# Cross-attention and FFN in one kernel: second-part products moved behind, two key items computed already turned, the last down item left whole

## The chip, the cores and the metric

The kernel runs on the 8 cores of one Trainium2 chip. Each core takes one of the 8 batch elements (128 rows of x and of the context) and all weights. The time is the device time of the slowest core in microseconds (us). PE is TensorE, DVE is VectorE, ACT is ScalarE, POOL is GpSimd, SP is SyncE, which issues the DMAs here.

## What is computed

For one batch element, with D = 512, 32 heads of 128, INTER = 1376:

```python
xn  = layernorm(x)
q   = rmsnorm(xn) * ln_weight @ w_q.T;  k = ctx @ w_k.T;  v = ctx @ w_v.T      # 512 -> 4096 each
s   = softmax(where(mask, q k^T + position_bias, -inf)) per head
x   = x + xn + (s v) @ w_out.T                                                 # 4096 -> 512
h   = silu(xn2 @ Wg.T * ag) * (xn2 @ Wu.T * au),   xn2 = layernorm(x)          # 512 -> 1376
out = x + (h @ Wd.T) * ad                                                      # 1376 -> 512
```

All inputs are float32.

## The kernel before, in words

The work is cut into 41 items: q, k, v and o (output projection) for each of 8 groups of 4 heads, then gate g, up u and down d for three blocks of FFN columns (512, 512 and 384 wide: 1376 padded to 1408). Each item has 1 MB of weights (0.75 MB in the last blocks). `SLOTS` (line 29) is the order of the items on PE, with the small steps that stand ahead of each: "turn" (PE transposes q and k of a group), "scores", "turn_probs" (PE transposes the probabilities), "values", "turn_x", "turn_hidden".

The products are made in three parts. ACT copies the weights to a reduced-precision tile w_hi (`make_hi`, L332), DVE makes the rest w_lo = raw - w_hi (`make_lo`, L454; for d items L451, which also multiplies by au), and the activations are split in the same way. PE then runs `parted_products`: for each of 4 chunks x_hi*w_hi (L621) and x_hi*w_lo (L622), and behind them four times x_lo*w_hi (L628): 12 matmuls 128x512. Before each chunk it waits for `lo_ready`. k0, v0 and k1 (`WHOLE`) are not split: PE multiplies them in full float32 (L650), which shows as two records a matmul.

Weights come by DMA from SP's queue (`load`, L247 and L251) into a ring `raw` of 8 items; the load of item i waits until DVE has made w_lo of item i - 8. The first six items come in four DMAs each. w_hi and w_lo are rings of 5 items. ag comes behind o7's weights (L268), ad behind everything (L271).

ACT and DVE work in program order. `SLOTS` gives the fixed steps: on ACT the copies of projections out of PSUM (`take_projection`, L345), of the turned q and k (L351, L355), the exponentials (L362) and at_hi (L371); on DVE the masking and maximum (L462, L464), the normalisation (L468, L470), the copy of the turned probabilities pt (`take_probs`, L478) and at_lo (L483). In the gaps between them each makes as many pieces of w_hi or w_lo as the hand-written lists `HI_FILL` and `LO_FILL` say, one number per gap. An item has two pieces, the first six and the d items four (d2 three).

q and k of a group go PE -> PSUM -> ACT copy (L345) -> PE transposes (`turn`, L702) -> ACT copy to qT, kT -> scores (L712). POOL adds the mask to the bias tiles (L298). Behind o7 DVE forms y and the normalised rows (L543, L548), PE turns them (`turn_x`, L688), ACT loads the Silu table (L413) and makes xT_hi (L417), and PE starts g0.

At the end d2's products go in two column parts (384 and 128) into two banks, and for each part DVE multiplies by ad (L604) and adds y (L606); two DMAs write the result.

Of the kernel before, what the change touches and what calls it, by code (L numbers as in the profile page):

```python
# [5 lines left out]
S, D, H, DH = 128, 512, 32, 128  # L6
# [7 lines left out]
FFP = FC * P  # L14
FB = [(c, min(c + DC, FC)) for c in range(0, FC, DC)]
EPS = 1e-5
# [5 lines left out]
WARM_UP = 8  # L22
FIRST = 6
FIRST_LOADS = 4
FIRST_GROUPS = 2
# [20 lines left out]
PROJECTIONS = [item for item in ITEMS if item[0] in "kqv"]  # L46

WHOLE = {("k", 0), ("v", 0), ("k", 1)}
# [4 lines left out]
def chunk_width(item):  # L53

    kind, n = item
    return (FB[n][1] - FB[n][0]) * P if kind in "gu" else D


def chunks_of(item):

    kind, n = item
    return FB[n][1] - FB[n][0] if kind == "d" else DC

# [14 lines left out]
def made_by(item, piece):  # L78
# [4 lines left out]
HI_FILL = [0, 0, 0, 6, 2, 3, 0, 3, 0, 3, 1, 1, 0, 2, 0, 2, 2, 0, 3, 0, 3, 1, 0, 2, 2, 0, 2, 4, 0, 0, 0, 4, 1, 2, 1, 4, 0,  # L83
           0, 3, 0, 3, 1, 0, 0, 3, 0, 0, 2, 2, 3, 5, 5, 1, 1, 2, 2, 0]
LO_FILL = [0, 0, 6, 6, 2, 2, 0, 3, 0, 2, 1, 3, 0, 3, 2, 4, 0, 2, 2, 2, 2, 0, 4, 4, 1, 2, 4, 0, 3, 1, 0, 3, 0, 1, 0, 2, 1,
           4, 3, 0, 2, 1, 1, 1, 1, 5, 1]


def program(nc, x, ctxt, bias, wq_first, wk_first, wv_first, wq, wk, wv, wo, wgu, wgu_last, wd, wd_last, ag, ad, out):
# [8 lines left out]
    with ctx:  # L98
# [49 lines left out]

        ag_sb = sb("ag_sb", [P, FFP])
        ad_sb = kT  # L150
        gated = [flat(b) for b in bm[0:2]]
# [16 lines left out]
        pool_init = sem("pool_init")  # L168
        act_warm = sem("act_warm")
# [8 lines left out]
        x_turned, x_hi, x_lo = sem("x_turned"), sem("x_hi"), sem("x_lo")  # L178
        y_ready = sem("y_ready")
        mask_ready = sem("mask_ready")  # L180
# [7 lines left out]
        hid_turned, hT_hi, hT_lo = sem("hid_turned"), sem("hT_hi"), sem("hT_lo")  # L188
        scaled, result_ready, out_sent = sem("scaled"), sem("result_ready"), sem("out_sent")
# [18 lines left out]
        def part_of(ring, item, piece):  # L208
            width, chunks = chunk_width(item), pieces(item)[piece]
            return ring_place(ring, item)[:, chunks.start * width:chunks.stop * width]  # L210

        def chunk_of(ring, item, c, cols):
            start = c * chunk_width(item)
            return ring_place(ring, item)[:, start + cols.start:start + cols.stop]
# [4 lines left out]

        def loaded(i):  # L220

            return 16 * len(range(i, FIRST - 1, -RAW))

        @block.sync
        def _(sp):
# [9 lines left out]
            def load(i):  # L235
# [14 lines left out]
                width = chunk_width(item) * chunks_of(item)  # L250
                sp.dma_start(raw[i % RAW][:, 0:width], source(item)).then_inc(w_in[i % RAW], 16)  # L251
# [9 lines left out]
            for i in range(1, len(ITEMS)):  # L261
                load(i)
                kind, n = ITEMS[i]
                bias_after = {("v", 1): 0, ("v", 2): 1, ("v", G - 1): G - 1, **{("k", g + 1): g for g in range(2, G - 1)}}
                if (kind, n) in bias_after:
                    load_bias(bias_after[kind, n])
                if (kind, n) == ("o", G - 1):
                    sp.dma_start(ag_sb[:, :], ag.rearrange("(o n) -> o n", o=1).broadcast_to([P, FFP]))\  # L268
                        .then_inc(ag_in, 16)
            sp.wait_ge(scores_done, G)  # L270
            sp.dma_start(ad_sb[:, :], ad.rearrange("(o n) -> o n", o=1).broadcast_to([P, D])).then_inc(ad_in, 16)  # L271
# [6 lines left out]
        def _(pool):  # L278
# [36 lines left out]
            rsqrt(small[:, 0:1], small[:, 6:7], 1.0 / D, EPS * D * D).then_inc(scale_ready, 1)  # L315

        @block.scalar
        def _(act):
            act.wait_ge(pool_init, 3)
            act.activation(warm[:, :], minus_half[:, :], ACT.Exp).then_inc(act_warm, 1)  # L320

            def make_hi(item, piece):

                i = INDEX[item]
                if i < FIRST:
                    act.wait_ge(first_in[i][piece], 16)
                else:
                    act.wait_ge(w_in[i % RAW], loaded(i))
                if PLACE[item] >= SPLIT:
                    act.wait_ge(item_done, done(PARTED[PLACE[item] - SPLIT]))  # L330
                block = FB[item[1]][0] + piece if item[0] == "d" else 0
                act.activation(part_of(w_hi, item, piece), part_of(raw, item, piece), ACT.Copy,  # L332
                               scale=au_sb[:, block:block + 1] if item[0] == "d" else 1.0).then_inc(hi_ready, 1)

            def take_projection(kind, g):
                n = PROJECTIONS.index((kind, g))
                act.wait_ge(item_done, done((kind, g)))
                if kind == "q" and g >= 1:
                    act.wait_ge(turned, 2 * g)
                if kind == "k" and g >= 2:  # L340
                    act.wait_ge(turned, 2 * (g - 1))
# [5 lines left out]
            def take_turned_q(g):  # L347
                act.wait_ge(turned, 2 * g + 1)
# [4 lines left out]
            def take_turned_k(g):  # L353
                act.wait_ge(turned, 2 * g + 2)
                act.activation(kT[:, :], TURN[1][:, :], ACT.Copy).then_inc(kT_ready, 1)  # L355

            def exponentials(g):
# [6 lines left out]
                ins.then_inc(exp_done, 1)  # L364

# [19 lines left out]
            for before, item in SLOTS[:ATTENTION]:  # L385
                for what, g in before:
                    if what == "turn_x":
                        act.wait_ge(x_turned, 1)
# [6 lines left out]
                    elif what == "turn":  # L395
                        take_turned_q(g)
                        take_turned_k(g)
                        fill()
                    elif what == "values":
                        if g == G - 1:  # L400
                            source, heads = turned_probs(g)[1]
                            act.wait_ge(probs_turned, G + 1)
                            act.activation(columns(pt, heads), columns(source, heads), ACT.Copy).then_inc(last_pt_ready, 1)
                        take_values(g)
                        fill()
# [3 lines left out]
                if item in PROJECTIONS:  # L409
                    take_projection(*item)  # L410
                    fill()
# [33 lines left out]
        def _(dve):  # L445
            def make_lo(item, piece):

                dve.wait_ge(hi_ready, made_by(item, piece))
                if item[0] == "d":
                    block = FB[item[1]][0] + piece  # L450
                    dve.scalar_tensor_tensor(part_of(w_lo, item, piece), part_of(raw, item, piece), au_sb[:, block:block + 1],  # L451
# [54 lines left out]
            for before, item in SLOTS[:ATTENTION]:  # L506
# [14 lines left out]
                for what, g in before:  # L521
                    if what == "turn_x":
                        dve.wait_ge(x_hi, 1)
# [5 lines left out]
                    elif what == "turn_probs":  # L529
# [27 lines left out]
            def gate(n):  # L557
# [4 lines left out]
                if n >= 2:  # L562
                    dve.wait_ge(hid_ready, n - 1)
                dve.tensor_tensor(gated[n % 2][:, 0:width], GATE[n][:, 0:width],
                                  ag_sb[:, FB[n][0] * P:FB[n][1] * P], ALU.mult).then_inc(gated_ready, 1)
# [16 lines left out]
            for before, (kind, n) in SLOTS[ATTENTION:]:  # L582
                for what, block in before:
                    if what == "turn_hidden":
# [16 lines left out]
            for part, (dst, span) in enumerate(LAST_DOWN):  # L601
                cols = slice(span.start, span.stop)
                dve.wait_ge(item_done, done(ITEMS[-1]) + part)
                dve.tensor_tensor(result[:, cols], dst[:, 0:len(span)], ad_sb[:, cols], ALU.mult).then_inc(scaled, 1)  # L604
                dve.wait_ge(scaled, part + 2)
                dve.tensor_tensor(result[:, cols], result[:, cols], y[:, cols], ALU.add).then_inc(result_ready, 1)  # L606

        @block.tensor
        def _(pe):
            def parted_products(item, dst, stationary, start=True, stop=True, cols=None, wait_hi=None, wait_lo=None, between=None):  # L610
# [3 lines left out]
                ranges = pieces(item)  # L614
                for c in chunks:
                    for piece, of in enumerate(ranges):
                        if c == of.start:
                            pe.wait_ge(lo_ready, made_by(item, piece))
                    if wait_hi:
                        wait_hi(c)  # L620
                    pe.matmul(dst, stationary[0][:, c, :], chunk_of(w_hi, item, c, cols), start=start and c == 0, stop=False)  # L621
                    pe.matmul(dst, stationary[0][:, c, :], chunk_of(w_lo, item, c, cols), start=False, stop=False)  # L622
                if between:
                    between()
                for c in chunks:
                    if wait_lo:
                        wait_lo(c)
                    mm = pe.matmul(dst, stationary[1][:, c, :], chunk_of(w_hi, item, c, cols), start=False,  # L628
                                   stop=stop and c == chunks[-1])
# [9 lines left out]
            def project(kind, g):  # L639
                item = (kind, g)  # L640
                at_bank = PROJECTIONS.index(item)
# [16 lines left out]

            def out_projection(g):
                halves = len(value_parts(g))  # L660
                parted_products(("o", g), O_BANK[:, :], at[g % 2], start=g == 0, stop=g == G - 1,
# [3 lines left out]
            def gate_or_up(kind, n):  # L665
# [3 lines left out]
                parted_products(item, (GATE if kind == "g" else UP)[n][:, 0:chunk_width(item)], xT,  # L669
# [3 lines left out]
            def down(n):  # L673
                item = ("d", n)
                waits = {"wait_hi": halves_of(hT_hi, n, 1), "wait_lo": halves_of(hT_lo, n, 1)}
# [16 lines left out]
            def turn(g):  # L692
                pe.wait_ge(projected, max(PROJECTIONS.index(("q", g)), PROJECTIONS.index(("k", g))) + 1)
# [5 lines left out]
                for n, kind in enumerate("qk"):  # L699
                    for h in range(HG):  # L700
# [36 lines left out]
            def turn_hidden(n):  # L737
# [3 lines left out]
                for c in range(FB[n][1] - FB[n][0]):  # L741
                    cols = slice(c * S, (c + 1) * S)
                    mm = pe.transpose(TURN[n % 2][:, cols], hid[n % 2][:, cols], ident[:, :])  # L743
# [86 lines left out]
```

## Time and profile before

| | us |
|---|---|
| three runs | 164.65, 165.9, 179.04 (median 165.9) |
| the profiled execution | 166.0 |
| its span, slowest core (0) | 164.2 (the others 161.5 to 163.1) |
| PE busy on core 0 | 150.8 (92%) |
| DVE busy | 135.2 (82%) |
| ACT busy | 122.6 (75%) |
| moved by DMA | 46.24 MB, 282 GB/s over the span |

Time is the whole device time of an execution; the span runs from the first to the last instruction of a core. PEclk is the granted clock of TensorE, 1.00 for 2.4 GHz; a mean between 0.5 and 1 mixes stretches at 1.2 and at 2.4 GHz. Busy times of one engine are sums over its instructions, in which neighbours can overlap by some tens of ns; a matmul's record is longer than the distance to the next one, so PE's pace is read from start to start. "idle before" in brackets is the time for which the engine stood still, with what released it.

### The profile page before, as it was taken

To read this page: it belongs to the slowest core of one execution; us is meant where nothing else is said; L and a number is where in the kernel's file an instruction comes from. 1 tells how busy PE (TensorE), PEld (TensorE's weight loads), DVE (VectorE), ACT (ScalarE), POOL (GpSimd) and SP (SyncE) were. 2 spreads that over 40 slices of the span, in tenths; PEclk is the share of its full clock that TensorE was granted. 3 is DMA by queue.
4 is the path that set the end of the run, shared out by engine and by line. 5 is a ranking of instruction groups with operands and counts; after the bars stand their busy time and mean duration, and the time that the engine had idled before them with its cause. 6 is when DMAs were issued, how large, how long until landed. Compare 5 with 4: busy or idle time off the path is not lost.

```text
span 164.2 us, 2215 instructions; the slowest of 8 cores (161.5 to 164.2 us)
## 1 busy us (share of the span) xinstructions
PE 150.8 (92%) x745; PEld 120.1 (73%) x745; DVE 135.2 (82%) x168; ACT 122.6 (75%) x220; POOL 18.1 (11%) x24
## 2 busy tenths in 40 slices
PE   6859996999979999999999999998997959999992
PEld 6415355788858888888888888786885737889881
DVE  0121785989999999899999999999995969969983
ACT  3112789769989998989799889889869796876600
POOL 1013003003040003041003002220000005000000
PEclk9999999999999999999999999999999995999998
DMA  5999999999999999999999999999999999600001
GB/s 146 222 295 344 331 332 356 341 264 326 321 341 327 341 342 343 322 363 327 343 346 334 343 347 335 343 313 290 257 329 349 328 349 355 239 7 4 0 2 64
DMA packets 10523, 46.24 MB, mean 282 GB/s; under 512 B 1168, under 2 KB 1424, under 8 KB 6416
## 3 DMA queue, kind: packets, MB, share of 16 engines
q1 hardware_dynamic: 10512, 46.10, 85.5%
q8 instruction: 6, 0.10, 0.2%
q14 instruction: 5, 0.04, 0.1%
HBM read 45.83 MB, written 0.26 MB: 281 GB/s over the span
## 4 chain that ended last, share of the span: by engine, by line
DMA 28%; DVE 28%; PE 24%; SPq 11%; ACT 4%; issue 3%; ACTq 0%; DVEq 0%
DVE w_lo L454 19%; DMA raw<-in_wgu 15%; DMA raw<-in_wo 13%; SPq L247 8%; PE bank L621 7%; PE bank L622 7%; PE bank L628 7%; DVE pr L470 2%; ACT w_hi L332 2%; DVE negmax L464 2%; DVE sc L462 1%; DVE at_lo L483 1%; SPq L251 1%; ACT L413 1%; PE bank L743 1%
## 5 line engine op out<-in xcount | busy, mean ns | idle before, releaser
L454 DVE TENSOR_TENSOR w_lo<-raw,w_hi 128x1024 fp32r<-128x1024 f32 (+2 forms) x76 | 87.6, 1195 | 4.3 <-ACT w_hi L332 4.0
L332 ACT ACTIVATE w_hi<-raw 128x1024 fp32r<-128x1024 f32 (+2 forms) x76 | 71.4, 976 | 11.7 <-DMA raw<-in_wo 2.4
L621 PE MATMUL bank<-w_hi,cT_hi 128*128 128x512 f32 (+2 forms) x62 | 24.5, 398 | 0.4 <-DVE w_lo L454 0.3
L621 PE MATMUL bank<-w_hi,xT_hi 128*128 128x512 f32 (+1 forms) x56 | 23.4, 417 | 0.5 <-ACT xT_hi L417 0.5
L622 PE MATMUL bank<-w_lo,cT_hi 128*128 128x512 f32 (+2 forms) x62 | 23.7, 384 | 0.0
L622 PE MATMUL bank<-w_lo,xT_hi 128*128 128x512 f32 (+1 forms) x56 | 22.2, 397 | 0.0
L298 POOL TENSOR_TENSOR bias<-bias,maskadd 128x512 f32<-128x512 f32 x8 | 12.8, 1600 | 80.9 <-DMA bias<-in_bias 80.9
L628 PE MATMUL bank<-w_hi,cT_lo 128*128 128x512 f32 (+2 forms) x62 | 16.2, 382 | 0.0
L628 PE MATMUL bank<-w_hi,xT_lo 128*128 128x512 f32 (+1 forms) x56 | 15.1, 393 | 0.0
L621 PE MATMUL bank<-w_hi,at_hi 128*128 128x512 f32 x36 | 14.7, 408 | 0.2 <-ACT at_hi L371 0.2
L621 PEld LDWEIGHTS bank<-w_hi,xT_hi 128*128 128x128 f32 x56 | 10.8, 193 | 4.7 <-issue 1.8
L621 PEld LDWEIGHTS bank<-w_hi,cT_hi 128*128 128x128 f32 x62 | 11.7, 188 | 3.3 <-DVE w_lo L454 1.2
L622 PE MATMUL bank<-w_lo,at_hi 128*128 128x512 f32 x36 | 14.1, 391 | 0.0
L650 PE MATMUL bank<-raw,ctx_raw 128*128 128x512 f32 x24 | 11.7, 616 | 2.2 <-DMA raw<-in_wv_first 1.7
L362 ACT ACTIVATE pr<-sc,negmax 128x128 f32<-128x128 f32 x32 | 12.4, 389 | 1.0 <-DVE negmax L464 0.9
L628 PEld LDWEIGHTS bank<-w_hi,cT_lo 128*128 128x128 f32 x62 | 11.5, 188 | 2.3
L622 PEld LDWEIGHTS bank<-w_lo,cT_hi 128*128 128x128 f32 x62 | 11.7, 188 | 1.9
L628 PEld LDWEIGHTS bank<-w_hi,xT_lo 128*128 128x128 f32 x56 | 10.9, 197 | 2.2
L622 PEld LDWEIGHTS bank<-w_lo,xT_hi 128*128 128x128 f32 x56 | 10.9, 194 | 1.6
L650 PEld LDWEIGHTS bank<-raw,ctx_raw 128*128 128x128 f32 x24 | 4.4, 201 | 8.2 <-issue 4.8
L712 PE MATMUL bank<-kT,qT 128*128 128x128 f32 x64 | 8.7, 279 | 1.3 <-ACT kT L355 1.1
L628 PE MATMUL bank<-w_hi,at_lo 128*128 128x512 f32 x36 | 9.8, 393 | 0.0
(79 smaller groups left out, 194.0 us busy)
## 6 DMA issues: line engine op xcount, KB each, us to landing
raw<-in_wo SPq DMA_DIRECT2D x8, 1024.0 KB, 21.5
raw<-in_wq SPq DMA_DIRECT2D x6, 1024.0 KB, 21.9
raw<-in_wk SPq DMA_DIRECT2D x6, 1024.0 KB, 21.2
raw<-in_wv SPq DMA_DIRECT2D x6, 1024.0 KB, 21.9
raw<-in_wgu SPq DMA_DIRECT2D x4, 1024.0 KB, 25.2
raw<-in_wk_first SPq DMA_DIRECT2D x8, 256.0 KB, 7.2
raw<-in_wv_first SPq DMA_DIRECT2D x8, 256.0 KB, 8.8
raw<-in_wq_first SPq DMA_DIRECT2D x8, 256.0 KB, 9.7
```

The lines of the kernel that those rows point to most:

```text
L247: sp.dma_start(raw[i % RAW][:, part * width:(part + 1) * width], {"q": wq_first, "k": wk_first, "v": wv_first}[kind][n, part]).then_inc(fi ...
L298: pool.tensor_tensor(bm[g % BIAS][:, :, :], bm[g % BIAS][:, :, :], maskadd[:, :, :].broadcast_to([P, HG, S]), ALU.add).then_inc(bm_ready, 1)
L332: act.activation(part_of(w_hi, item, piece), part_of(raw, item, piece), ACT.Copy, scale=au_sb[:, block:block + 1] if item[0] == "d" else 1 ...
L362: ins = act.activation(pr[:, h, :], sc[:, h, :], ACT.Exp, bias=negmax[:, h:h + 1], scale=1.0, accum_out=rowsum[:, h:h + 1])
L454: dve.tensor_tensor(part_of(w_lo, item, piece), part_of(raw, item, piece), part_of(w_hi, item, piece), ALU.subtract).then_inc(lo_ready, 1)
L464: dve.tensor_reduce(negmax[:, :], sc[:, :, :], AX.X, ALU.max, negate=True).then_inc(max_ready, 1)
L470: dve.scalar_tensor_tensor(pr[:, :, :], pr[:, :, :], some[:, 0:1], rinv[:, :, :].broadcast_to([P, HG, S]), ALU.mult, ALU.mult).then_inc(pr ...
L621: pe.matmul(dst, stationary[0][:, c, :], chunk_of(w_hi, item, c, cols), start=start and c == 0, stop=False)
L622: pe.matmul(dst, stationary[0][:, c, :], chunk_of(w_lo, item, c, cols), start=False, stop=False)
L628: mm = pe.matmul(dst, stationary[1][:, c, :], chunk_of(w_hi, item, c, cols), start=False, stop=stop and c == chunks[-1])
L650: mm = pe.matmul(dst, ctx_raw[:, c, :], chunk_of(raw, item, c, range(GW)), start=c == 0, stop=c == DC - 1)
L712: mm = pe.matmul(S_BANK[:, cols], qT[:, cols], kT[:, cols], start=True, stop=True)
```

## The change

- `parted_products` runs x_hi*w_hi and x_lo*w_hi for each chunk first, waiting for `hi_ready` only, and the x_hi*w_lo products last (two chunks behind for items among the first six). The o items and g0 keep the old order (`fresh=True`).
- k0 and k1 (`TURNED`) are computed by `turned_products`: the weights are the stationary operand and the context moves, so that the result is already transposed in the bank `TURN[1]`. A product with a row of zeros opens the bank, 16 float32 products of 128x128 follow. Their copies by L345 and their transposes in `turn` are gone; kT of group 0 is copied right behind k0.
- The copy of the turned probabilities moves from DVE to ACT for groups 0 to 6 (`PROBS_BY_ACT`), at "turn_probs" in ACT's order; group 7's first half stays on DVE.
- The padding of the FFN columns is gone: the last g and u are 352 wide instead of 384, the last row chunk of d2 has 96 rows, and its weights come by a DMA of their own (`wd_end`).
- d2 joins `WHOLE`: no w_hi and w_lo; ACT makes the turned hidden values times au in three copies, POOL multiplies d2's three weight chunks by ad, and PE multiplies in full float32, again in the column parts 384 and 128. DVE only adds y at the end. ad is loaded ahead of d2.
- `HI_FILL` and `LO_FILL` are new lists. In ACT's order this puts, for instance, q1's first piece ahead of the copies of q0 and v1; both pieces of v2 ahead of qT and kT of group 1; the exponentials of group 1 behind both pieces of o0; those of group 7 ahead of g0's pieces; and u0 and g1's first piece, instead of g1 and u1's first piece, as the last ones ahead of the Silu table. `SLOTS` is unchanged.

The diff, cut to its core:

```diff
+PROBS_BY_ACT = range(0, G - 1)
...
+FIRST_BEHIND = 2
...
-WHOLE = {("k", 0), ("v", 0), ("k", 1)}
+
+WHOLE = {("k", 0), ("v", 0), ("k", 1), ("d", 2)}
+
+TURNED = {("k", 0), ("k", 1)}
+PROJECTIONS = [item for item in ITEMS if item[0] in "kqv" and item not in TURNED]
+
+ROWS = [(kind, g) for g in range(G) for kind in "qk" if (kind, g) not in TURNED]
...
-    return (FB[n][1] - FB[n][0]) * P if kind in "gu" else D
+    return min(FB[n][1] * P, FF) - FB[n][0] * P if kind in "gu" else D
...
-HI_FILL = [0, 0, 0, 6, 2, 3, 0, 3, 0, 3, 1, 1, 0, 2, 0, 2, 2, 0, 3, 0, 3, 1, 0, 2, 2, 0, 2, 4, 0, 0, 0, 4, 1, 2, 1, 4, 0,
-           0, 3, 0, 3, 1, 0, 0, 3, 0, 0, 2, 2, 3, 5, 5, 1, 1, 2, 2, 0]
-LO_FILL = [0, 0, 6, 6, 2, 2, 0, 3, 0, 2, 1, 3, 0, 3, 2, 4, 0, 2, 2, 2, 2, 0, 4, 4, 1, 2, 4, 0, 3, 1, 0, 3, 0, 1, 0, 2, 1,
-           4, 3, 0, 2, 1, 1, 1, 1, 5, 1]
-
-
-def program(nc, x, ctxt, bias, wq_first, wk_first, wv_first, wq, wk, wv, wo, wgu, wgu_last, wd, wd_last, ag, ad, out):
+HI_FILL = [0, 0, 0, 9, 0, 1, 4, 0, 2, 0, 2, 0, 0, 2, 1, 0, 2, 1, 0, 3, 0, 2, 3, 0, 0, 1, 3, 0, 2, 0, 3, 0, 0, 0, 3, 0, 2,
+           2, 0, 3, 1, 0, 2, 1, 1, 2, 0, 2, 0, 1, 1, 0, 0, 2, 2, 3, 4, 5, 2, 0, 0, 4, 0]
+LO_FILL = [0, 0, 6, 5, 3, 2, 2, 0, 2, 4, 0, 2, 7, 0, 2, 4, 1, 2, 6, 0, 3, 4, 2, 3, 2, 0, 1, 1, 2, 1, 3, 2, 2, 2, 1, 0, 0,
+           3, 4]
...
+                if item == ("d", len(FB) - 1):
+                    width -= D
+                    sp.dma_start(raw[i % RAW][0:LAST_ROWS, width:width + D], wd_end).then_inc(w_in[i % RAW], 16)
...
+                if i == len(ITEMS) - 1:
+                    sp.wait_ge(scores_done, G)
+                    sp.dma_start(ad_sb[:, :], ad.rearrange("(o n) -> o n", o=1).broadcast_to([P, D])).then_inc(ad_in, 16)
...
+            last = ITEMS[-1]
+            pool.wait_ge(ad_in, 16)
+            pool.wait_ge(w_in[INDEX[last] % RAW], loaded(INDEX[last]))
+            for c in range(chunks_of(last)):
+                weights = chunk_of(raw, last, c, range(D))
+                pool.tensor_tensor(weights, weights, ad_sb[0:rows_of(last, c), :], ALU.mult).then_inc(ad_scaled, 1)
...
+            def take_probs(g):
+
+                source, heads = turned_probs(g)[-1]
+                act.wait_ge(probs_turned, g + len(turned_probs(g)))
+                if 1 <= g < G - 1:
+                    act.wait_ge(pv_done, g)
+                act.activation(columns(pt, heads), columns(source, heads), ACT.Copy)\
+                    .then_inc(pt_ready if g < G - 1 else last_pt_ready, 1)
...
+                    elif what == "turn_probs" and g in PROBS_BY_ACT:
+                        take_probs(g)
                         fill()
...
+                if ("d", n) in WHOLE:
+                    for c in blocks:
+                        rows, block = rows_of(("d", n), c), FB[n][0] + c
+                        act.activation(hT_whole[n][0:rows, c, :], TURN[n % 2][0:rows, c * S:(c + 1) * S], ACT.Copy,
+                                       scale=au_sb[0:rows, block:block + 1]).then_inc(hT_made, 1)
...
-                dve.tensor_tensor(result[:, cols], dst[:, 0:len(span)], ad_sb[:, cols], ALU.mult).then_inc(scaled, 1)
-                dve.wait_ge(scaled, part + 2)
-                dve.tensor_tensor(result[:, cols], result[:, cols], y[:, cols], ALU.add).then_inc(result_ready, 1)
+                dve.tensor_tensor(result[:, cols], dst[:, 0:len(span)], y[:, cols], ALU.add).then_inc(result_ready, 1)
...
+                if fresh:
+                    for c in chunks:
+                        wait_weights(lo_ready, c)
+                        if wait_hi:
+                            wait_hi(c)
+                        product(0, w_hi, c, first=start and c == chunks[0])
+                        product(0, w_lo, c)
+                    if between:
+                        between()
+                    for c in chunks:
+                        if wait_lo:
+                            wait_lo(c)
+                        mm = product(1, w_hi, c, last=stop and c == chunks[-1])
+                else:
+                    behind = FIRST_BEHIND if INDEX[item] < FIRST else len(chunks)
+                    for c in range(chunks[0], chunks[-1] + 1 + behind):
+                        if c in chunks:
+                            wait_weights(hi_ready, c)
+                            if wait_hi:
+                                wait_hi(c)
+                            product(0, w_hi, c, first=start and c == chunks[0])
+                            if wait_lo:
+                                wait_lo(c)
+                            product(1, w_hi, c)
+                        if c - behind in chunks:
+                            wait_weights(lo_ready, c - behind)
+                            mm = product(0, w_lo, c - behind, last=stop and c - behind == chunks[-1])
...
+            def turned_products(item):
+
+                kind, g = item
+                dst = TURN["qk".index(kind)]
+                if kind == "q":
+                    pe.wait_ge(x_whole, 1)
+                else:
+                    pe.wait_ge(ctx_in, 16)
+                if g >= 1:
+                    pe.wait_ge(qT_ready if kind == "q" else kT_ready, g)
+                pe.wait_ge(zeros_set, 1)
+                pe.matmul(dst[:, :], zeros[:, 0:P], zeros[:, :], start=True, stop=False)
+                for c in range(DC):
+                    moving = x_turned_whole[:, c * S:(c + 1) * S] if kind == "q" else ctx_raw[:, c, :]
+                    if INDEX[item] < FIRST:
+                        if c % (DC // FIRST_LOADS) == 0:
+                            pe.wait_ge(first_in[INDEX[item]][c * FIRST_LOADS // DC], 16)
+                    elif c == 0:
+                        pe.wait_ge(w_in[INDEX[item] % RAW], loaded(INDEX[item]))
+                    for h in range(HG):
+                        mm = pe.matmul(dst[:, h * S:(h + 1) * S], chunk_of(raw, item, c, range(h * DH, (h + 1) * DH)), moving,
+                                       start=False, stop=c == DC - 1 and h == HG - 1)
+                mm.then_inc(item_done, 1)
...
+                if item in WHOLE:
+                    pe.wait_ge(w_in[INDEX[item] % RAW], loaded(INDEX[item]))
+                    for dst, cols in [(DOWN, range(D))] if n < len(FB) - 1 else LAST_DOWN:
+                        for c in range(chunks_of(item)):
+                            rows = rows_of(item, c)
+                            pe.wait_ge(hT_made, sum(chunks_of(("d", b)) for b in range(n) if ("d", b) in WHOLE) + c + 1)
+                            if n == len(FB) - 1:
+                                pe.wait_ge(ad_scaled, c + 1)
+                            mm = pe.matmul(dst[:, 0:len(cols)], hT_whole[n][0:rows, c, :], chunk_of(raw, item, c, cols),
+                                           start=c == 0 and (n == 0 or n == len(FB) - 1),
+                                           stop=c == chunks_of(item) - 1 and n >= len(FB) - 2)
+                        mm.then_inc(item_done, 1)
+                    return
```

## Rows read from the trace of the kernel before

**Rows 1.** The cores: span and mean granted TensorE clock.
```profile
core 0: 164.2 us, clock 0.985
...
core 5: 163.1 us, clock 0.995
```
**Rows 2.** Stretches of core 0: from:to, length, busy us (records) by engine, PEclk, DMA, GB/s.
```profile
core 0: us, PE busy (x) PEld busy (x) DVE busy (x) ACT busy (x) POOL busy (x), PEclk, DMA share, GB/s
50.00:113.00 63.00, 62.86 (x336) 53.30 (x335) 61.93 (x66) 57.26 (x104) 7.91 (x5) 1.00 1.00 337
113.00:132.00 19.00, 16.98 (x97) 14.20 (x96) 16.33 (x21) 15.50 (x29) 0.00 (x0) 1.00 0.99 314
...
135.00:139.30 4.30, 4.30 (x13) 3.35 (x13) 4.30 (x6) 2.91 (x5) 2.41 (x2) 0.60 1.01 355
```
**Rows 3.** The load of g1's weights alone: issue, and time to landing.
```profile
L251 SPq DMA_DIRECT2D raw<-in_wgu x1: 328/328/328, 104.3 to 104.3; - x1
...
DMA to landing us min/median/max: 24.1/24.1/24.1
```
**Rows 4.** Timeline behind o7, ACT and PE: start us, us, engine, line, operation.
```profile
132.85 1.28 ACT L413 ACT_TABLE_LOAD   x1
...
134.76 0.47 PE L621 MATMUL bank<-w_hi,xT_hi 128*128 128x512 f32 x1 [0.47 <-ACT xT_hi L417]
```
**Rows 5.** Timeline of PE: the turned probabilities of groups 1, 6 and 7.
```profile
49.31 0.66 PE L721 MATMUL bank<-ident,pr 128*128 128x128 f32 x4 [1.00 <-DVE pr L470]
...
115.06 0.66 PE L721 MATMUL bank<-ident,pr 128*128 128x128 f32 x4 [0.94 <-DVE pr L470]
...
126.79 0.66 PE L721 MATMUL bank<-ident,pr 128*128 128x128 f32 x4 [0.91 <-DVE pr L470]
```
**Rows 6.** Timeline of PE: the scores of groups 0 and 1.
```profile
28.42 1.13 PE L712 MATMUL bank<-kT,qT 128*128 128x128 f32 x8 [1.05 <-ACT kT L355]
...
40.61 1.13 PE L712 MATMUL bank<-kT,qT 128*128 128x128 f32 x8 [0.19 <-issue]
```
**Rows 7.** Timeline of ACT, first 40 us.
```profile
24.91 1.91 ACT L332 ACTIVATE w_hi<-raw 128x512 fp32r<-128x512 f32 x3 [0.38 <-DMA raw<-in_wq_first]
26.72 0.58 ACT L345 ACTIVATE v<-bank 128x512 f32<-128x512 f32 x1
...
29.75 2.01 ACT L332 ACTIVATE w_hi<-raw 128x1024 fp32r<-128x1024 f32 x2 [0.96 <-DMA raw<-in_wq]
...
37.05 1.06 ACT L332 ACTIVATE w_hi<-raw 128x1024 fp32r<-128x1024 f32 x1 [1.37 <-DMA raw<-in_wv]
```
**Rows 8.** Chain that ended last, in order of time: start us, us, what.
```profile
50.20 0.23 PE bank L622
...
53.60 0.89 PE bank L712 x8
```
**Rows 9.** Timeline of DVE: four w_lo pieces in a row.
```profile
91.28 4.62 DVE L454 TENSOR_TENSOR w_lo<-raw,w_hi 128x1024 fp32r<-128x1024 f32 x4
```
**Rows 10.** Groups of instructions: busy us, mean ns of one, idle before.
```profile
L478 DVE COPY pt<-bank 128x512 f32<-128x512 f32 (+1 forms) x8 | 5.2, 650 | 0.8 <-PE bank L721 0.8
```
**Rows 11.** Timeline at the end: PE's first product of d2, DVE's first and last.
```profile
158.29 0.33 PE L621 MATMUL bank<-w_hi,cT_hi 128*128 128x384 f32 x1
...
160.14 0.56 DVE L604 TENSOR_TENSOR sc<-bank,kT 128x384 f32<-128x384 f32 x1 [0.18 <-PE bank L628]
...
161.53 0.29 DVE L606 TENSOR_TENSOR sc<-sc,y 128x128 f32<-128x128 f32 x1
```
**Rows 12.** Timeline of POOL and DVE near 102 us; the d items' w_lo by group.
```profile
101.78 1.46 POOL L298 TENSOR_TENSOR bias<-bias,maskadd 128x512 f32<-128x512 f32 x1 [12.11 <-DMA bias<-in_bias]
...
102.01 6.80 DVE L454 TENSOR_TENSOR w_lo<-raw,w_hi 128x1024 fp32r<-128x1024 f32 x4
...
L451 DVE SCALAR_TENSOR_TENSOR w_lo<-raw,x_row,w_hi 128x512 fp32r<-128x512 f32 x11 | 7.9, 746 | 0.0
```
**Rows 13.** The load of d2's weights: issue on SP; size and median us to landing.
```profile
128.85 0.33 SPq L251 DMA_DIRECT2D raw<-in_wd_last  x1
...
raw<-in_wd_last SPq DMA_DIRECT2D x1, 768.0 KB, 15.7
```

More of the change, by code:

```diff
@@ L62, in chunks_of, with rows_of @@
     return FB[n][1] - FB[n][0] if kind == "d" else DC
+def rows_of(item, chunk):
+    return LAST_ROWS if item[0] == "d" and FB[item[1]][0] + chunk == FC - 1 else P
 def pieces(item):
@@ L328, in make_hi @@
                     act.wait_ge(w_in[i % RAW], loaded(i))
+                if item == ITEMS[-1]:
+                    act.wait_ge(ad_scaled, piece + 1)
                 if PLACE[item] >= SPLIT:
@@ L331, in make_hi @@
                 block = FB[item[1]][0] + piece if item[0] == "d" else 0
-                act.activation(part_of(w_hi, item, piece), part_of(raw, item, piece), ACT.Copy,
-                               scale=au_sb[:, block:block + 1] if item[0] == "d" else 1.0).then_inc(hi_ready, 1)
+                scale = au_sb[0:rows_of(item, piece), block:block + 1] if item[0] == "d" else 1.0
+                act.activation(part_of(w_hi, item, piece), part_of(raw, item, piece), ACT.Copy, scale=scale)\
+                    .then_inc(hi_ready, 1)
             def take_projection(kind, g):
@@ L337, in take_projection @@
                 act.wait_ge(item_done, done((kind, g)))
[L338 to L341, printed above, removed]
+                if ("q", g - 1) in ROWS and kind == "q":
+                    act.wait_ge(turned, turns("q", g - 1))
+                if ("k", g - 2) in ROWS and kind == "k":
+                    act.wait_ge(turned, turns("k", g - 2))
                 if kind == "v" and g >= 2:
@@ L347, in take_turned_q @@
             def take_turned_q(g):
-                act.wait_ge(turned, 2 * g + 1)
+                if ("q", g) in TURNED:
+                    act.wait_ge(item_done, done(("q", g)))
+                else:
+                    act.wait_ge(turned, turns("q", g))
                 if g >= 1:
@@ L410, in _ @@
                     take_projection(*item)
+                    fill()
+                elif item in TURNED and item[1] == 0:
+                    take_turned_q(0) if item[0] == "q" else take_turned_k(0)
                     fill()
@@ L528, in _ @@
                         fill()
-                    elif what == "turn_probs":
+                    elif what == "turn_probs" and g not in PROBS_BY_ACT:
                         take_probs(g)
@@ L583, in _ @@
                 for what, block in before:
-                    if what == "turn_hidden":
+                    if what == "turn_hidden" and ("d", block) not in WHOLE:
                         take_hidden_rest(block)
@@ L623, in parted_products, with product @@
[L623 to L629, printed above, removed]
+                def product(part, ring, c, first=False, last=False):
+                    rows = rows_of(item, c)
+                    return pe.matmul(dst, stationary[part][0:rows, c, :], chunk_of(ring, item, c, cols), start=first, stop=last)
@@ new lines, in wait_weights @@
+                def wait_weights(made, c):
+                    for piece, of in enumerate(pieces(item)):
+                        if c == of.start:
+                            pe.wait_ge(made, made_by(item, piece))
+                if fresh:
[11 more added lines that the diff above has]
+                        mm = product(1, w_hi, c, last=stop and c == chunks[-1])
+                else:
+                    behind = FIRST_BEHIND if INDEX[item] < FIRST else len(chunks)
[11 more added lines that the diff above has]
+                            mm = product(0, w_lo, c - behind, last=stop and c - behind == chunks[-1])
@@ L699, in turn @@
                 for n, kind in enumerate("qk"):
+                    if (kind, g) in TURNED:
+                        continue
                     for h in range(HG):
```

106 lines of the change are left out of this document (66 added, 40 removed).

## The prediction

> **What bounds the kernel now.** I read the spans of the cores first. The profiled execution took 166.0 us; its slowest core, 0, spans 164.2 us at a mean clock of 0.985, and the next one, core 5, 163.1 us [rows 1]. So 1.8 us lie around the span, and the execution stands beside the median of the three times shown (165.9 us); 2% of that is 3.3 us, which is about what a measurement of this kernel can tell from no change. Then the table of stretches of core 0 [rows 2]: from 50 to 113 us PE is busy 62.86 of 63.0 us, DVE 61.93, ACT 57.26. The DMA share is 1.00 there too, but DMA is ahead: g1's weights land at 104.3 + 24.1 = 128.4 us [rows 3], and PE comes to g0, two items ahead of it, only at 134.76 [rows 4]. So PE sets the end, and what counts is where PE stands still. From 113 to 132 us it idles 19.0 - 16.98 = 2.0 us; between attention and FFN it waits for the layer norm; and from 135 to 139.3 us it runs at a granted clock of 0.60 (1.2 GHz for most of it), which costs 4.3 x 0.4 = 1.7 us on this core alone [rows 2].
>
> The waits by name come next. Three times PE waits 0.9 to 1.0 us for the normalised probabilities before it can turn them: at 49.31 (group 1), 115.06 (group 6) and 126.79 (group 7) [rows 5]; the last two are the idle time of 113 to 132. At the start the scores of group 0 wait 1.05 us for ACT's copy of kT and begin at 28.42, those of group 1 begin at 40.61 [rows 6]. There ACT is held up by landings: q1's first piece at 24.9, q2 at 29.75, v2 at 37.05 [rows 7].
>
> **Turned k0 and k1.** k0 and k1 lose four transposes each. A 128x128 fp32 record goes at 0.89/8 = 0.11 us (the scores of a group are four products of two records each) [rows 8], so four transposes of one record save 0.44 us. The products become 16 x 2 records x 0.11 = 3.55 us where four 512-wide ones have 8 records of four times the columns, 8 x 0.45 = 3.6 us by the same pace. The zeroing product is not in the trace: at least 0.23 us, the pace of a 512-wide reduced-precision product [rows 8], at most two fp32 records, 0.9 us; its operands are fp32r, so I take 0.23. For k0 it lies in time in which PE waits for data. PE net: about -0.25 us per item (-0.3 to +0.4), early, where landings come last. Were the 32 weight loads not hidden, at twice the pace, k1 would cost 3.5 us more; the scores, which also load new weights for each record, speak against it. ACT loses two copies of 0.58 us [rows 7], and kT of group 0 is no longer copied between qT and the scores.
>
> **Second parts' products last.** Items other than o and g0 no longer wait for w_lo before they start: PE starts on w_hi and comes to w_lo after eight products, 8 x 0.23 = 1.8 us later [rows 8], while a w_lo piece takes DVE 4.62/4 = 1.15 us [rows 9]. The PE work is the same; only starts that wait for data get earlier. I followed the new order by hand. (1) ACT: q1's first piece lands at 24.9 and takes 0.64, copies of q0 and v1, q1's second piece, qT: scores 0 start at 27.6 instead of 28.42, 0.8 us earlier. (2) q2 lands at 29.75, its first piece is made at 30.75, and PE ends it about 1.3 us earlier. (3) v2 lands at 37.05, and the new order has both v2 pieces (2.0 us) and qT, kT (1.0 us) ahead of scores 1: they start at 40.1 instead of 40.61, so the gain shrinks to 0.5 us. (4) From there PE has scores 0.9, v2 2.7, two sets of transposes 0.9 and o0 2.7 us: group 1's probabilities are turned at 47.4 instead of 49.31, if they are ready. The new order has group 1's exponentials straight behind the two o0 pieces, which puts the normalised ones at 46.4. **Gain by 50 us: 1.9 us** (0.5 to 3.0). Behind it PE has work without a break, so this is carried on unless something is late.
>
> **Probabilities' copies.** Seven copies of 0.65 us leave DVE [rows 10] and come to ACT at about 0.6 us. From 50 to 113 us there are four: ACT goes from 57.26 to 59.7 of 63 us, DVE from 61.93 to 59.3; both stay under PE's 62.86 [rows 2]. The added wait sits on ACT's queue: behind it stand w_hi pieces, qT and kT, and PE waits for those. By my count the copy finds its transposes done within 0.5 us; I price it at nothing because PE runs several items behind the landings there; without this cover it is up to 1 us a time. In groups 6 and 7 the normalisation now stands earlier (the pt copy ahead of the masking is gone; group 7's exponentials no longer stand behind g0's landing). I take 1.7 of the 1.85 us of the two waits [rows 5], 0 to 1.85. So o7 ends 3.6 us earlier.
>
> **Layer norm.** ACT makes g1's first piece ahead of the table load. With g1 landing at 128.4 [rows 3] and 1.0 us for the piece, the table load starts at 129.45 at the earliest; it started at 132.85, and g0 1.91 us behind it [rows 4]. So g0 starts at 131.4 at best: the gain is capped at 3.4 us, and o7's 3.6 us are nearly all kept. **I take 3.3 us at g0.** Nothing ahead of g1 in SP's queue changes but 16 KB of ag, so the landing stays.
>
> **The tail.** Behind g0 PE works without a break. No padding: 24 products of 384 columns at three quarters of 0.23 us [rows 8] lose 32/384: -0.35 us. d2 whole: its products become 3 chunks x 2 records x 0.45 = 2.7 us of fp32. Before, they start at 158.29, and DVE's four operations behind them run from 160.14 to 161.53 + 0.29 = 161.82; two of the four remain, and the first runs beside PE's second part [rows 11]. So from d2's start to DVE's end it was 3.5 us and is 2.7 + 0.1 + 0.3 = 3.1 us: -0.4 us. Moving ad ahead of d2 and giving d2 a second DMA adds one issue with nothing but the output behind it on SP; the last scores, for which ad waits, lie ahead of the turning at 126.79 [rows 5].
>
> The price is POOL's: three multiplies 128x512, the shape of the mask addition (1.46 us) [rows 12], once ad and d2 have landed (d2 at 128.9 + 15.7 = 144.6 us) [rows 13]; three in a row end by 149 to 152; d2's products start near 153. They are not late, but DVE is slowed beside POOL: four w_lo pieces beside two POOL operations took 6.80 us, four without took 4.62, so 1.1 us for each [rows 9, 12]. In that stretch DVE makes d0's and d1's w_lo (0.746 us each) [rows 12], and from u1's end to d1's last products I count some 9 us of DVE work in 10 us of PE's: about 1 us of slack. Not every POOL operation meets such a piece. Cost between 0 and 3.3 - 1.0 = 2.3 us; I take 1.0. Tail: -0.75 + 1.0 = +0.25 us.
>
> The Trainium skill's page "SBUF — State Buffer", section "Who interferes with whom", says that a VectorE instruction with two SBUF inputs and a GpSimd one that reads SBUF exclude each other for a whole instruction. The trace agrees in kind, with 1.1 us lost per operation of 1.46 us. By the rule's full hold the three would cost 4.4 - 1.0 = 3.4 us instead of 1.0, and the sum below would be 164.8 us.
>
> **Sum.** 166.0 - 3.3 + 0.25 = 162.95 us if a core's clock falls behind the layer norm as core 0's did. If none does, the other cores count: 163.1 + 1.8 - 3.05 = 161.85 us. One core of eight fell; PE's gap there gets a little longer. I take the middle, **162.4 us**.
>
> **Rivals.** A: the POOL multiplies meet DVE's pieces in full, 2.3 (rows) instead of 1.0 us: 162.4 + 1.3 = 163.7, to 164.8 where each holds DVE throughout. For: DVE runs d pieces back to back in that stretch. Against: gate, hidden and rest operations lie between. Chance 0.17. B: the starts that come earlier only reach the landings, and the waits of groups 6 and 7 come back in another place: gain 1.0 instead of 3.3: 162.4 + 2.3 = 164.7. For: ACT waits for landings at 24.9, 29.75 and 37.05 [rows 7]. Against: PE's lag behind the landings has grown to over 12 us at g0. Chance 0.16. C, slower: ACT, in order, waits in each group for PE's transposes with qT and kT queued behind, and PE then waits for kT as it does at 28.42, 1.05 us [rows 6]; in 7 groups 7.4 us, against 3.05 won (0.25 lost again in the tail): 166.0 - 3.05 + 7.4 = 170.3. It decides once ACT's backlog eats the 3.3 us that it has left of 63 (63 - 59.7). Chance 0.06. D: all waits go, DVE's slack covers POOL, no clock falls: the other cores count, 163.1 + 1.8 - 3.4 - 0.75 = 160.75. Chance 0.14. Forecast, 161.4 to 163.2: 0.47.
>
> Range 160.4 to 165.0: it takes in D, A and B and leaves C out. Under 162.6 lies a little over half of the forecast's chance, D and a part of A's low end: faster 0.46; slower by over 2% only C: 0.05; the rest, 0.49, within 2%.
>
> **What would show it.** Scores 0 near 27.6 and scores 1 near 40.1 us; group 1's turning near 47.4 with no wait for pr; no wait above 0.4 us between 113 and 128; g0 at 131 to 132 behind a table load that waited for g1's landing; w_lo pieces over 1 us beside POOL near 145 to 150 and d1 a little late; one DVE operation behind the last product. It is wrong if PE waits for kT or pr in most groups (C), if g0 starts after 133.5 (B), or if d1 ends over 2 us late (A).

## The result and the profile after

The changed kernel takes 164.0 us (median of 6) beside 166.44 us of the kernel before (6 runs): ratio 0.988, 95% interval 0.984 to 0.992. It is 1.2% faster, about half of what was forecast (162.4 from 166.0 us, 2.2%). In some executions, on other chips in most, some or all cores of one die or of both run at a lower clock; ratios leave these executions out, and so do the times below, while mean spans and counts of cores leave out these dies.

On the slowest core the front came out close to what was worked out. The timeline of PE on that core, 2, gives the scores of groups 0 and 1, the turned probabilities of groups 1, 6 and 7, the turning behind the layer norm, and g0:

```profile
27.50 1.16 PE L856 MATMUL bank<-kT,qT 128*128 128x128 f32 x8 [0.83 <-ACT qT L392]
...
40.37 0.91 PE L856 MATMUL bank<-kT,qT 128*128 128x128 f32 x6 [0.51 <-issue]
...
47.91 0.60 PE L865 MATMUL bank<-ident,pr 128*128 128x128 f32 x4
...
112.17 0.60 PE L865 MATMUL bank<-ident,pr 128*128 128x128 f32 x4
...
122.81 0.63 PE L865 MATMUL bank<-ident,pr 128*128 128x128 f32 x4
...
129.78 0.70 PE L830 MATMUL bank<-ident,nrm 128*128 128x128 f32 x4 [1.18 <-DVE nrm L629]
131.58 0.47 PE L698 MATMUL bank<-w_hi,xT_hi 128*128 128x512 f32 x1 [1.10 <-ACT xT_hi L481]
```

27.5, 40.4 and 47.9 us stand for the forecast 27.6, 40.1 and 47.4 [rows 5, 6]; the waits for the probabilities of groups 1, 6 and 7 are gone, and g0 starts at 131.6 (131.4 forecast, 134.8 before on core 0 [rows 4]). Core 2 is among the early ones: in the mean of the eight cores of each profile, the gain is 0.6 us at the scores of group 0, 0.1 at those of group 1, 1.4 at group 1's turning and 2.8 at g0.

PE stands still twice here: 1.18 us for the layer norm, as before, and then 1.10 us for ACT, whose table load stands behind g1's landing, as the timeline of ACT on that core shows:

```profile
128.59 1.06 ACT L370 ACTIVATE w_hi<-raw 128x1024 fp32r<-128x1024 f32 x1 [0.65 <-DMA raw<-in_wgu]
129.67 1.28 ACT L477 ACT_TABLE_LOAD   x1
```

Part of what was won was lost again behind g0. First the cores (span, mean granted clock): five of eight are under 1.00.

```profile
core 0: 160.3 us, clock 0.987
core 1: 160.4 us, clock 0.989
core 2: 162.6 us, clock 0.990
core 3: 160.7 us, clock 0.989
core 4: 160.6 us, clock 1.000
core 5: 160.2 us, clock 0.988
```

The stretches say where (columns as in [rows 2], PE alone); core 0 first:

```profile
131.60:136.00 4.40, 4.40 (x13) 0.61 1.02 326
```

and core 2:

```profile
131.60:136.00 4.40, 4.40 (x19) 1.00 1.01 329
148.00:153.00 5.00, 3.38 (x14) 1.00 0.00 0
153.30:157.00 3.70, 3.70 (x11) 0.54 0.00 0
```

Cores 0, 1, 3 and 5 run g0 at a mean of about 0.6, where 4.4 x 0.39 = 1.7 us of full clock are missing; from g0's start to the end of the span they need 28.7 to 29.3 us, 1.2 to 1.8 more than core 7 (27.5), whose clock held and which shows no wait for w_lo. Core 2 keeps 2.4 GHz there, stands still in d0 between 148 and 153 us, and falls behind that: 3.7 x 0.46 = 1.7 us. Why it stands still, the timeline of PE on core 2 shows:

```profile
150.25 0.50 PE L698 MATMUL bank<-w_lo,cT_hi 128*128 128x512 f32 x1 [0.45 <-DVE w_lo L521]
151.92 0.50 PE L698 MATMUL bank<-w_lo,cT_hi 128*128 128x512 f32 x1 [1.18 <-DVE w_lo L521]
```

and for the same time that of DVE:

```profile
146.83 5.04 DVE L521 SCALAR_TENSOR_TENSOR w_lo<-raw,x_row,w_hi 128x512 fp32r<-128x512 f32 x3
```

and that of POOL:

```profile
146.64 4.68 POOL L349 TENSOR_TENSOR raw<-raw,kT 128x512 f32<-128x512 f32 x3 [11.74 <-DMA raw<-in_wd_last]
```

Three w_lo pieces of d0 take 5.04 us beside POOL's three multiplies, and PE waits 0.45 + 1.18 = 1.6 us for them. A piece that meets no POOL operation takes 0.74 us (core 2, from 152.29 on). From g0's start to the end of the span core 2 needs 162.6 - 131.6 = 31.0 us: 27.5 + 1.6 + 1.7 = 30.8 us account for nearly all of it. Before, the cores without a fallen clock needed 27.7 to 28.0 us.

### The profile page after: what moved, and what is told of

Read it like the earlier page. It is cut to its first block and busy times, and to the rows that moved or that the text cites. A ratio compares the mean times of both kernels' runs of the same rounds, so it can differ in the third digit from the quotient of the medians.

```text
span 162.6 us, 2282 instructions; the slowest of 8 cores (160.1 to 162.6 us)
## 1 busy us (share of the span) xinstructions
PE 152.0 (93%) x781; PEld 124.9 (77%) x781; DVE 130.0 (80%) x155; ACT 122.9 (76%) x225; POOL 24.5 (15%) x27
## 5 line engine op out<-in xcount | busy, mean ns | idle before, releaser
L326 POOL TENSOR_TENSOR bias<-bias,maskadd 128x512 f32<-128x512 f32 x8 | 14.5, 1816 | 78.8 <-DMA bias<-in_bias 78.8
L698 PE MATMUL bank<-w_hi,xT_hi 128*128 128x512 f32 (+1 forms) x56 | 22.2, 397 | 1.4 <-ACT xT_hi L481 1.1
L698 PE MATMUL bank<-w_hi,cT_hi 128*128 128x512 f32 x56 | 22.7, 405 | 0.0
L698 PE MATMUL bank<-w_hi,cT_lo 128*128 128x512 f32 x56 | 21.9, 392 | 0.0
L698 PE MATMUL bank<-w_hi,xT_lo 128*128 128x512 f32 (+1 forms) x56 | 20.9, 381 | 0.0
L698 PE MATMUL bank<-w_lo,cT_hi 128*128 128x512 f32 x56 | 15.8, 394 | 1.6 <-DVE w_lo L521 1.6
L698 PE MATMUL bank<-w_lo,xT_hi 128*128 128x512 f32 (+1 forms) x56 | 15.6, 382 | 0.0
L698 PEld LDWEIGHTS bank<-w_lo,cT_hi 128*128 128x128 f32 x56 | 10.5, 188 | 4.6 <-DVE w_lo L521 2.4
L399 ACT ACTIVATE kT<-bank 128x512 f32<-128x512 f32 x8 | 4.8, 596 | 7.4 <-PE bank L784 7.4
L784 PEld LDWEIGHTS bank<-ctx_raw,raw 128*128 128x128 f32 x64 | 9.2, 233 | 0.7 <-issue 0.7
```

The source lines that it names most:

```text
L326: pool.tensor_tensor(bm[g % BIAS][:, :, :], bm[g % BIAS][:, :, :], maskadd[:, :, :].broadcast_to([P, HG, S]), ALU.add).then_inc(bm_ready, 1)
L698: return pe.matmul(dst, stationary[part][0:rows, c, :], chunk_of(ring, item, c, cols), start=first, stop=last)
L784: mm = pe.matmul(dst[:, h * S:(h + 1) * S], chunk_of(raw, item, c, range(h * DH, (h + 1) * DH)), moving, start=False, stop=c == DC - 1 and ...
```

## The experiments

Two theories. P: POOL's multiplies delay d0's and d1's w_lo on DVE. C: the clock that falls behind a longer wait at the layer norm is the loss. The first four ran on one chip, so did the next four, and the last three; the changed kernel itself ran only beside the last. "Mean span" is over all cores counted, of all executions; "to fall" is said of a core whose granted clock falls to 1.2 GHz for a stretch.

**Without POOL's multiplies.** POOL's loop and the waits on it are taken out; DVE's end is as before:

```diff
-                pool.tensor_tensor(weights, weights, ad_sb[0:rows_of(last, c), :], ALU.mult).then_inc(ad_scaled, 1)
...
+                dve.tensor_tensor(result[:, cols], dst[:, 0:len(span)], ad_sb[:, cols], ALU.mult).then_inc(scaled, 1)
```

> The changed kernel with POOL's three multiplies taken out: d2's weights stay unscaled and DVE multiplies by ad at the end, as before. Theory P (POOL beside DVE delays d0's and d1's w_lo): PE has no wait above 0.2 us for w_lo of d items on any core; cores whose clock holds behind the layer norm take about 27.3 us from g0's start to the end of the span instead of 27.5 to 31.0; DVE's longer end gives 0.4 us back; time 162.5 us, 1.5 less than the changed kernel. Theory C (the clock that falls behind the layer norm is the loss, POOL is hidden): waits for d's w_lo go, but cores with a fallen clock set the end as before; time 164.0 to 164.4.

No core waits for w_lo of a d item. Of the four cores counted in the profile two fell at g0 and need 28.9 and 29.0 us from there, the other two 27.5. Time 166.54 and 167.16 us (167.98 before): P's waits go, C's loss stays. The times expected were for the first chip and are not to be compared with these.

**Table load ahead of g1's first piece.**

```diff
-  ... 0, 0, 2, 2, 3, 4, 5, 2, 0, 0, 4, 0]
+  ... 0, 0, 2, 2, 2, 5, 5, 2, 0, 0, 4, 0]
```

> The changed kernel with the Silu table load ahead of g1's first piece on ACT (one number of the fill list moved to the next gap). Both theories: the wait for xT_hi ahead of g0 falls from 1.1 to 0.3 us and g0 starts about 0.8 us earlier on the cores that waited. Theory C: with the shorter gap at most one or two cores of eight have a clock under 0.6 behind the layer norm; time 162.8 or less. Theory P: more cores reach d0 early and wait there for w_lo, 1.5 to 2.5 us; what is won at g0 is lost at d0; time 163.5 to 164.2.

The wait for xT_hi is 0.30 us on all cores. Of the four cores whose clock was whole up to there, none falls at g0, but all four then wait for d items' w_lo, 0.6 to 1.8 us in sum, and two of them fall behind that wait and need 30.6 and 31.1 us, as core 2 of the changed kernel; the other two need 28.8. Time 165.56 us, in one execution only.

**Both.**

> Both edits of the two kernels before. If both theories hold, each for the cores on which it acts, the tail is about 27.3 us from a g0 at 130.7 to 132: spans near 159, time 161.3. If only P holds, as the first kernel; if only C, as the second.

All eight cores need 27.5 to 27.6 us from g0 (27.3 expected), with the clock at 1.00 until PE's last product and no wait for w_lo. g0 starts at 133.2 to 134.8 us, later than the 130.7 to 132 expected, and the times are 164.34 and 162.91 us. The three w_lo pieces of d0 (timeline of DVE, core 0):

```profile
148.98 2.07 DVE L512 SCALAR_TENSOR_TENSOR w_lo<-raw,x_row,w_hi 128x512 fp32r<-128x512 f32 x3
```

2.07 instead of 5.04 us: POOL's three operations cost DVE 3.0 us on core 2 of the changed kernel, 1.0 each. Mean spans: before 165.3, without POOL 162.9, table first 162.4, both 160.6 us. Either edit alone leaves about 2 us that both together win.

**PE kept busy in the layer norm's gap.**

```diff
+            def keep_busy(count):
+                for _ in range(count):
+                    pe.matmul(PT_BANK[:, 0:P], ident[:, :], ident[:, :], start=True, stop=True)
```

> The changed kernel with ten products of the identity with itself added on PE in the layer norm's gap, five ahead of the transposes and five behind them, 1.1 us each five, into a bank that nobody reads. Theory C: PE does not stand still there, no core shows a granted clock under 0.9 from g0 on until d0; g0 starts when it did or up to 0.6 us later; cores that lost 1.7 us no longer do, but they then reach d0 early and meet POOL if P holds too: time 163.5. If the clock falls all the same, idle time in the gap is not what lets it fall.

None of the four cores counted in the profile falls at g0; all of them wait for d0's w_lo instead (0.2 to 1.0 us) and need 27.9 to 28.5 us. That fits C, but where about half of the cores fall, four that do not could be chance; the last kernel below is the better test. Mean span 162.7 us, 2.1 above both edits, time 166.59 and 165.15: against P keeping PE busy does nothing.

**Parts of the change undone,** each on top of "both". The base, once more:

> The third kernel again (no POOL multiplies, table load ahead of g1's first piece), as the one beside which the next three are read. Expected: g0 to the end of the span 27.5 us on every core with an unbroken clock; PE turns group 0's scores about 0.8 us and starts g0 about 3 us ahead of the kernel before on the same chip.

Seven cores need 27.5 to 27.8 us; core 0 fell at g0 once more, at a wait of 0.30 us for xT_hi, and needs 29.3. Ahead of the transposes it had waited 1.46 us, the other seven 1.18. Mean span 160.1 us (before 164.5).

Old order of the products (`if fresh:` -> `if True:`):

> As the kernel beside it, but every item has its products in the old order (x_hi*w_hi and x_hi*w_lo first, waiting for w_lo; x_lo*w_hi last). Theory of the prediction (the earlier starts on w_hi carry the gain by 50 us and remove the waits at the turned probabilities): group 1's probabilities are turned at least 1.0 us later, g0 starts 1.5 to 2.5 us later, time 1.5 us or more longer. Rival (the fill lists and the lighter DVE carry it, the order is worth nothing once the queues run ahead): g0 within 0.5 us.

Mean span 162.1 us: with these fill lists the order is worth 2.0 us. g0 starts 1.3 us later in the mean of the profiled execution, and the tail grows from 27.5 us to between 27.9 and 28.3, which I had not expected. So the rival falls, but the theory holds only in part. Group 1's probabilities are turned 0.2 us later in the mean (49.4 against 49.2), not 1.0; the lag comes behind them, 2.1 us at group 2's turning (64.8 against 62.7), and between 49 and 65 us PE waits 1.0 us a core for w_lo instead of 0.1. And the waits at the turned probabilities of groups 1, 6 and 7 stay away with the old order too: something else in the change removed them, the fill lists or the lighter DVE, which these runs do not tell apart.

k0 and k1 not turned (`TURNED = set()`, one gap more in ACT's list):

> As the kernel beside it, but k0 and k1 are multiplied as before (context standing, four 512-wide products, copies by ACT and transposes). Prediction: PE loses about 0.25 us an item and ACT's two copies and kT come back ahead of scores 0: scores 0 start 0.5 us later, by g0 0.5 us or less are left. Rival (turning was a loss: weight loads of 32 records not hidden): k1's products are shorter here and scores 0 start up to 3 us earlier.

Mean span 160.2 us, 0.1 us from the base: worth nothing that shows, and no loss. The scores of group 0 start at 28.5 us in the mean of the cores counted (28.7 in the base), not 0.5 us later as expected, nor 3 us earlier.

Probabilities copied by DVE (`PROBS_BY_ACT = range(0)`):

> As the kernel beside it, but DVE copies the turned probabilities in all groups; ACT's pieces behind each copy move to the gap before, DVE's are divided around it. Prediction: with 0.65 us more per group DVE is at PE's own pace, and the normalisation of groups 6 and 7 comes later: waits for pr of 0.3 to 1 us return and g0 starts 0.5 to 1.5 us later. Rival (who copies makes no difference, PE is ahead of nothing in these groups): g0 within 0.3 us.

Mean span 162.7 us, 2.6 us longer, and g0 starts 2.3 us later in the mean, more than forecast. The waits for pr at group 7 come back at 0.2 to 0.3 us only; the larger loss was not forecast: at 65 to 66 us every core waits 1.2 to 2.1 us for w_lo, where the base waits 0.4 us at most. The fill lists had to be divided anew by hand for it, so copy and lists are not told apart; that it "makes no difference" is refuted for these lists only.

**The changed kernel, the two edits, and PE kept busy in three gaps, on one chip.**

> The changed kernel itself, on the chip on which the next two run. Expected: several cores wait 0.6 us or more for xT_hi ahead of g0, about half of these then show a clock near 0.6 and need 28.7 to 29.3 us from g0 to the end of the span; those that keep their clock wait for d0's w_lo and need 28.3 to 31.

> No POOL multiplies, table load ahead of g1's first piece. Expected beside the changed kernel on the same chip: g0 0 to 0.8 us earlier, 27.5 us from there on cores with an unbroken clock, spans of undisturbed cores 1.2 us shorter in the mean, time 1 to 1.5 us shorter. If P and C were only peculiar to one chip, no difference within 0.5 us.

> As the kernel beside it, with products of the identity added in three gaps of PE: three ahead of group 0's transposes, three ahead of its scores, five ahead of the layer norm's transposes. The kernel beside it shows a clock of 0.60 to 0.74 between 28 and 32 us on some cores, behind a wait of PE of 1.5 us, and seldom one behind the layer norm. Theory C: no such stretch is left on any core, the slowest core comes closer to the others, time 0.5 to 1.5 us shorter than the kernel beside it. Rival: the clock falls where it fell, and the added products cost up to 0.7 us where the gap is shorter than they are.

| | ratio to before (95%) | mean span, us |
|---|---|---|
| before | 1 | 165.2 |
| changed kernel | 0.984 (0.981 to 0.987) | 162.7 |
| both edits | 0.975 (0.970 to 0.981) | 160.6 |
| both edits, PE kept busy | 0.974 (0.970 to 0.977) | 160.6 |

All eight cores of the changed kernel wait 0.9 to 1.7 us for xT_hi here; two fall at g0, a quarter and not the half expected, and the other six wait for w_lo of d0 (0.2 to 1.2 us) and need 27.9 to 29.2 us from g0. With both edits no core does either; the mean span is 2.1 us shorter (1.2 expected) and the median time 1.5 us (165.65 and 164.16; 1 to 1.5 expected), about what the forecast for the change was off. In the profiled execution of the third of these kernels no core is under 0.996, and over its six executions 4 of 48 cores show a mean of 0.99 or less, where the kernel beside it has 17 of 48. So in these runs products in the gaps do hold the clock, also between 28 and 32 us, where the kernel beside it (both edits alone) shows this stretch of PE on core 2:

```profile
28.00:32.00 4.00, 3.16 (x13) 0.65 0.95 320
```

and in its timeline of PE, core 2, these waits ahead of it:

```profile
27.54 0.66 PE L837 MATMUL bank<-ident,q 128*128 128x128 f32 x4 [1.33 <-ACT q L374]
29.03 1.95 PE L847 MATMUL bank<-kT,qT 128*128 128x128 f32 x8 [0.84 <-ACT qT L383]
```

But its time is the same (164.01 and 164.16 us): the 0.5 us expected did not come. The traces say why in part. In the three profiles with both edits alone, the 10 of 24 cores that fell near 29 us are 1.0 us behind the other 14 at the scores of group 1 and only 0.4 at g0; and the added products start the scores of group 0 at 29.2 us instead of 28.6 in the mean, while those of group 1 start at 41.5 in both. Most of either difference is made up by g0.

## Why the prediction was right in the front and wrong in the tail

**Right:** PE as the bound, and the start on the profiled core, where scores, turning and g0 lie within about 0.5 us of the forecast; the gain at g0 was 3.2 us (3.3), though 2.8 in the mean of the cores. The cap by g1's landing held: 131.4 forecast, 131.6 measured. Turning k0 and k1 is worth about nothing, as forecast (0.1 us by mean span).

**Right in number, not in place:** the order of the products is worth 2.0 us, but not "by 50 us", where the prediction had it: with the order undone 0.2 us is missing at group 1's turning, the rest behind it. That the forecast for group 1's turning came out to 0.5 us is luck in so far as most of that gain does not hang on the order.

**Wrong, first term:** "Cost between 0 and 3.3 - 1.0 = 2.3 us; I take 1.0", for POOL beside DVE. The price per operation was right (1.1 from [rows 12], 1.0 measured), but "Not every POOL operation meets such a piece" was not, on the core that counts: there all three met one, because DVE came to d0's pieces (146.83) just as d2's weights had landed and POOL started (146.64). On the other seven cores one or two pieces of the three take 1.6 to 1.8 us instead of 0.74. PE's wait, 1.6 us on the profiled core, lies inside the range, 0.6 above what was taken; on 4 of the 8 cores of the changed kernel's profile there was such a wait, of 0.2 to 1.6 us. The page's rule ("SBUF — State Buffer", section "Who interferes with whom", of the Trainium skill) speaks of a whole instruction held; the trace has 1.0 us lost for each operation of about 1.56 us (4.68 / 3; 1.3 us for one that meets no piece), less than the whole.

**Wrong, second term:** "One core of eight fell; PE's gap there gets a little longer. I take the middle." The cap that I had worked out is the same thing as a longer stop of PE: the wait for xT_hi, 0.3 to 0.6 us before, became 0.65 to 1.3 us on five cores, and four of these fell. Over all profiles the clock fell at g0 on 8 of 17 cores that waited 0.65 us or more for xT_hi, on 2 of 55 that waited 0.6 us or less, and on none of 12 whose gap was filled with products. The prediction took a fall as an even chance for the whole chip; since the slowest core counts, a chance of one half per core is near to certainty for the chip.

**What the sum had no term for:** a fall behind POOL's wait. Counting one fall at g0 as certain would have given 162.95 us, only 0.55 more. But a core that loses time at g0 comes to d0 late and meets little of POOL (waits of 0 to 0.2 us on the six such cores of the changed kernel's two profiles), and one that keeps its clock there waits at d0 and may fall behind that, as core 2 did. So on nearly every core one term or the other strikes, and on the slowest 1.6 and 1.7 us together: from g0 it needs 31.0 us where the forecast left 162.4 - 1.8 - 131.4 = 29.2. These 1.8 us and 0.2 at g0 are what the profiled execution (164.38 us) lies above the forecast.

The other tail terms held: with POOL's multiplies and waits gone and DVE's four operations kept, 27.8 became 27.5 us (-0.35 forecast for the padding; d2 in float32 costs nothing that shows). DVE's shorter end gives its 0.4 us: from the end of PE's last product to the end of the span the changed kernel's cores take 2.5 to 2.8 us, those with four operations 3.1 to 3.3.

## What to carry to other kernels

When an edit moves an early stage forward, ask which landing now gates the next one: a gain that ends in a wait for a transfer is also a stop of PE, and where that stop got longer here, 8 of 17 cores fell behind it and lost 1.2 to 1.8 us by the end. Price such risks for the slowest of eight cores, not for one. And an idle engine is not free: POOL's 4.7 us of multiplies cost DVE up to 3 us, while the DVE operations that they replaced were worth 0.4 us.

## What was not expected of the hardware

A core's clock also fell in the middle of the FFN, behind waits of 0.45 and 1.18 us with one product of 0.50 us between them (core 2, stretch 153.3 to 157, granted clock 0.54). Two cores of the kernel with the table load first fell there too, behind 0.64 and 1.17 us and behind 0.15 and 1.17 us. On one core of the changed kernel's second profile the same two waits, 0.15 and 1.17 us, let no clock fall, nor, on six cores of these kernels and of the one kept busy, did a single wait of 1.0 to 1.2 us there: the waits alone do not decide it. It fell also near 29 us behind waits of 1.33 and 0.84 us with four transposes between them (0.65). Single stops of 1.0 us for the probabilities before [rows 5] did not show it: from 113 to 132 us the clock stood at 1.00 [rows 2].
